# A token shift moved from copies into the address of x and y, with whole rounding, halved sums and new instruction lists

### What does this kernel compute?

```python
x = layernorm(x + attn(x))                # stage 1: one causal attention, 4 x 1024 x 128
def shift_tokens(t):                      # channels 64..127 come from the token before
    a, s = jnp.split(t, 2, -1)
    s = jnp.pad(s, ((0, 0), (1, 0), (0, 0)))[:, :-1]
    return jnp.concatenate([a, s], -1)
def ffn_layer(x, g, bln, W1, b1, W2, b2):
    mu = x.mean(-1, keepdims=True); var = ((x - mu) ** 2).mean(-1, keepdims=True)
    hg = ((x - mu) / jnp.sqrt(var + 1e-05) * g + bln) @ W1 + b1
    a, gate = jnp.split(hg, 2, -1)
    return a * jax.nn.gelu(gate, approximate=False) @ W2 + b2
for i in range(6):                        # stage 2: six layers, 16 heads of 64, window 32
    x = attn_layer(shift_tokens(x), Wqkv[i], q_scale[i], k_scale[i], Wo[i]) + x
    x = ffn_layer(shift_tokens(x), ...) + x
x = layernorm(x1 + x)                     # x1: what stage 1 gave
```

### Which lines change?

x and y are kept with rows 64 to 127 one column further right, so a plain read of all 128 rows is the shifted tensor. Writers of x and y that don't want the shift in their sources are done in two halves of 64 rows; the readers of the shifted tensor become one instruction. xr gets a buffer of its own. The lists of the four compute engines are put in a new order, with delays to match.

```diff
+        def shifted_half(buf, h, c, n):
+            return buf[h * DH:(h + 1) * DH, c + h:c + h + n]
...
                 def centre(f):
-                    cols = chunk_cols(f)[1]
-                    pe.wait_ge(ysh_ready, 2 * f + 2)
+                    c0, cols = chunk_cols(f)
+                    pe.wait_ge(y_done, 2 * last_tile(f) + 2)
                     take(pe, LN_BANK, (xr_ready, f + 1))
-                    nc.tensor.matmul(ps[:, LN_BANK, 0:cols], centre_w[:, :], ysh[:, 0:cols], start=True, stop=True).then_inc(centred, 1)
+                    nc.tensor.matmul(ps[:, LN_BANK, 0:cols], centre_w[:, :], yT[:, c0:c0 + cols], start=True, stop=True).then_inc(centred, 1)
...
                 def x_out(qt):
                     act.wait_ge(s1_xt, qt + 1)
-                    nc.scalar.copy(xT[:, PAD + qt * P:PAD + (qt + 1) * P], ps[:, 7, 0:P]).then_inc(s1_xtsb, 1)
+                    for h in range(2):
+                        nc.scalar.copy(shifted_half(xT, h, PAD + qt * P, P), ps[h * DH:(h + 1) * DH, 7, 0:P]).then_inc(s1_xtsb, 1)
...
-                    nc.scalar.copy(xs_hi[0:64, T % 2, :], xT[0:64, c:c + P]).then_inc(xhi_ready, 1)
-                    nc.scalar.copy(xs_hi[64:128, T % 2, :], xT[64:128, c - 1:c - 1 + P]).then_inc(xhi_ready, 1)
+                    nc.scalar.copy(xs_hi[:, T % 2, :], xT[:, c:c + P]).then_inc(xhi_ready, 1)
...
-                    nc.vector.tensor_tensor(xs_lo[0:64, T % 2, :], xT[0:64, c:c + P], xs_hi[0:64, T % 2, :], ALU.subtract).then_inc(xs_ready, 1)
-                    nc.vector.tensor_tensor(xs_lo[64:128, T % 2, :], xT[64:128, c - 1:c - 1 + P], xs_hi[64:128, T % 2, :],
-                                            ALU.subtract).then_inc(xs_ready, 1)
+                    nc.vector.tensor_tensor(xs_lo[:, T % 2, :], xT[:, c:c + P], xs_hi[:, T % 2, :], ALU.subtract).then_inc(xs_ready, 1)
...
                 def add_x(T):
-                    nc.vector.tensor_tensor(yT[:, o:o + P], ps[:, 1, 0:P], xT[:, o:o + P], ALU.add).then_inc(y_done, 1)
-                def shift(f):
-                    dve.wait_ge(y_done, last_tile(f) + 1)
-                    nc.vector.tensor_copy(ysh[0:64, 0:cols], yT[0:64, c0:c0 + cols]).then_inc(ysh_ready, 1)
-                    nc.vector.tensor_copy(ysh[64:128, 0:cols], yT[64:128, c0 - 1:c0 - 1 + cols]).then_inc(ysh_ready, 1)
+                    for h in range(2):
+                        nc.vector.tensor_tensor(shifted_half(yT, h, o, P), ps[h * DH:(h + 1) * DH, 1, 0:P], shifted_half(xT, h, o, P), ALU.add).then_inc(y_done, 1)
...
                 def add_y(f):
-                    nc.vector.scalar_tensor_tensor(out=xT[:, c0:c0 + cols], in0=ps[:, DOWN_BANK, 0:cols], scalar=vec[layer_of(f) % 2][:, 2:3],
-                                                   in1=yT[:, c0:c0 + cols], op0=ALU.add, op1=ALU.add).then_inc(x_done, 1)
+                    for h in range(2):
+                        x = shifted_half(xT, h, c0, cols) if layer_of(f) < LAYERS - 1 else xT[h * DH:(h + 1) * DH, c0:c0 + cols]
+                        nc.vector.scalar_tensor_tensor(out=x, in0=ps[h * DH:(h + 1) * DH, DOWN_BANK, 0:cols],
+                                                       scalar=vec[layer_of(f) % 2][h * DH:(h + 1) * DH, 2:3],
+                                                       in1=shifted_half(yT, h, c0, cols), op0=ALU.add, op1=ALU.add).then_inc(x_done, 1)
```

More of the change, by code:

```diff
@@ L69, in banks @@
             return ps[:, a:a + n, :].rearrange("p a c -> p (a c)")
-        xT = sb("xT", [P, PAD + TOKENS])
-        yT = sb("yT", [P, PAD + TOKENS])
+        xT = sb("xT", [P, PAD + TOKENS + 1])
+        yT = sb("yT", [P, PAD + TOKENS + 1])
         xnat = sb("xnat", [P, TOKENS])
@@ L118, in build @@
         rden = sb("rden", [P, 2, HEADS])
-        ysh = sb("ysh", [P, FCOLS])
+        xr = sb("xr", [P, FCOLS])
         xc = sb("xc", [P, FCOLS])
         sqc = sb("sqc", [P, FCOLS])
-        diag, xr = sqc, ysh
+        diag = sqc
         xn = sb("xn", [P, FCOLS])
@@ L178, in build @@
         wo_done, y_done = sem("wo_done"), sem("y_done")
-        ysh_ready, centred, xc_ready, sqc_ready = (sem(n) for n in ("ysh_ready", "centred", "xc_ready", "sqc_ready"))
+        centred, xc_ready, sqc_ready = (sem(n) for n in ("centred", "xc_ready", "sqc_ready"))
         var_done, var_ready, rstd_ready, diag_ready = (sem(n) for n in ("var_done", "var_ready", "rstd_ready", "diag_ready"))
@@ L318, in load_ff @@
         def load_ff(eng, l):
-            after(eng, x_done, NCH * l)
+            after(eng, x_done, 2 * NCH * l)
             eng.dma_start(w2[:, 0:2, :], rows("w2", l)[0:2 * P, :].rearrange("(j p) c -> p j c", p=P)).then_inc(ff_in, 16)
@@ L370, in build @@
         for bank, signal in ((0, s1_exp), (1, s1_exp), (2, s1_exp), (3, s1_exp), (4, s1_ptsb), (5, s1_ptsb), (6, s1_z), (7, s1_xtsb)):
-            bank_read[bank] = ((signal, TILES),)
+            bank_read[bank] = ((signal, 2 * TILES if signal is s1_xtsb else TILES),)
         def keys_of(qt):
@@ L434, in _ @@
                 nc.gpsimd.memset(mean_c[:, :], 1.0 / DIM).then_inc(pads, 1)
-                nc.gpsimd.memset(xT[:, 0:PAD], 0.0).then_inc(pads, 1)
-                nc.gpsimd.memset(yT[:, 0:PAD], 0.0).then_inc(pads, 1)
+                nc.gpsimd.memset(xT[:, 0:PAD + 1], 0.0).then_inc(pads, 1)
+                nc.gpsimd.memset(yT[:, 0:PAD + 1], 0.0).then_inc(pads, 1)
                 nc.gpsimd.memset(kpad[:, :, :, :], 0.0).then_inc(pads, 1)
@@ L504, in _ @@
                 for s in STEPS:
-                    at_chunk(s - 104, deviation)
-                    if s == 21:
+                    at_chunk(s - 105, deviation)
+                    at_tile(s - 106, norm_q)
+                    at_chunk(s - 186, last_deviation)
+                    at_tile(s - 106, scale_q)
+                    at_weights(s - 106, split_weights, K_PIECE)
+                    at_tile(s - 105, add_k)
+                    at_weights(s - 106, split_weights, Q_PIECE)
+                    at_weights(s - 105, split_weights, V_PIECE)
+                    if s == 2:
+                        keep_next(TILES - 2)
+                    at_weights(s - 106, split_weights, W1_PIECE)
+                    at_tile(s - 105, add_q)
+                    at_tile(s - 105, norm_k)
+                    if s == 22:
                         keep_next(TILES - 1)
@@ L509, in _ @@
                         keep(TILES - 3)
[L510 to L521, removed]
             @block.tensor
@@ L564, in turn_x @@
                     pe.wait_ge(s1_xn, qt + 1)
-                    after(pe, s1_xtsb, qt)
+                    after(pe, s1_xtsb, 2 * qt)
                     nc.tensor.transpose(ps[:, 7, 0:P], xn1[:, qt % 2, :], ident[:, :]).then_inc(s1_xt, 1)
@@ L630, in project_k @@
                 def project_k(T):
-                    pe.wait_ge(xs_ready, 2 * T + 2)
+                    pe.wait_ge(xs_ready, T + 1)
                     pe.wait_ge(w_split, PIECES * (T // TILES) + K_PIECE + 1)
@@ L691, in outputs @@
                 def outputs(T):
-                    take(pe, 1, (y_done, T + 1))
+                    take(pe, 1, (y_done, 2 * T + 2))
                     pe.wait_ge(wo_in, 16 * (T // TILES + 1))
@@ L739, in down @@
                     pe.wait_ge(hid_ready, 3 * f + 3)
-                    take(pe, DOWN_BANK, (x_done, f + 1))
+                    take(pe, DOWN_BANK, (x_done, 2 * f + 2))
                     for j, (c0, w) in enumerate(FCH):
@@ L748, in last_turn @@
                         tile, n = FF_CHUNKS[f % NCH]
-                        pe.wait_ge(x_done, f + 1)
+                        pe.wait_ge(x_done, 2 * f + 2)
                         bank = ring_bank["last", f] = 6 + len(ring_bank) % 2
@@ L757, in _ @@
                 for s in STEPS:
+                    at_tile(s - 52, turn_q, 0)
+                    at_tile(s - 52, turn_q, 1)
+                    if s == 31:
+                        turn_x(3)
+                    at_chunk(s - 55, last_turn)
+                    if s == 51:
+                        turn_x(4)
+                    at_chunk(s - 51, up, 0)
+                    at_chunk(s - 51, up, 1)
+                    if s == -2:
+                        last_probs()
+                    at_tile(s - 52, masks)
+                    at_tile(s - 53, turn_o, 0)
+                    at_tile(s - 53, turn_o, 1)
+                    at_tile(s - 52, scores, 0)
+                    at_chunk(s - 51, up, 2)
+                    at_tile(s - 53, outputs)
+                    at_tile(s - 52, lower, 0)
+                    at_chunk(s - 51, down)
+                    at_tile(s - 52, scores, 1)
+                    if s == 19:
+                        turn_x(2)
+                    at_tile(s - 51, values, 0)
+                    at_chunk(s - 50, centre)
+                    at_tile(s - 51, values, 1)
+                    at_tile(s - 52, lower, 1)
                     at_chunk(s - 50, variance)
@@ L762, in _ @@
                     at_chunk(s - 50, spread)
-                    if s == 50:
```

(114 more changed lines are left out.)

### What did one profiled run look like?

One profiled execution on the slowest core, in us unless ns is written; L12 is line 12 of the kernel. 1 busy time (PEld: TensorE's weight loads), 2 busy tenths in 40 slices (PEclk: granted clock), 3 DMA queues, 4 the chain that ended last, 5 costly groups with the idle time before them and its releaser, 6 DMA issues. The chain is left out here.

```text
span 618.6 us, 17540 instructions; the slowest of 8 cores (610.0 to 618.6 us)
## 1 busy us (share of the span) xinstructions
PE 569.6 (92%) x6675; PEld 472.6 (76%) x6675; DVE 496.0 (80%) x734; ACT 422.6 (68%) x732; POOL 459.8 (74%) x216
## 2 busy tenths in 40 slices
PE   5965899988999999999999999999999999999884
PEld 2654688867788878788878888788888788887673
DVE  0767989878898889898898888898988888988343
ACT  3624666856768768778858788867788777677531
POOL 7539998884888887897886888887987876876201
PEclk9987999997999999999999999999999999999985
DMA  8332343353333243433343443243332223221200
GB/s 232 97 86 56 101 99 91 86 114 80 91 88 99 78 116 102 120 76 100 80 117 95 109 104 88 76 121 109 90 99 71 71 68 79 63 71 45 70 2 21
DMA packets 34590, 55.09 MB, mean 89 GB/s; under 512 B 9806, under 2 KB 14156, under 8 KB 34508
## 3 DMA queue, kind: packets, MB, share of 16 engines
q1 hardware_dynamic: 31258, 50.45, 31.7%
q10 hardware_dynamic: 3250, 3.52, 2.0%
HBM read 22.14 MB, written 0.33 MB: 36 GB/s over the span
## 5 line engine op out<-in xcount | busy, mean ns | idle before, releaser
L1075 DVE TENSOR_TENSOR turn<-ps,rot 128x2048 f32<-128x2048 f32 x60 | 137.3, 2290 | 16.4 <-ACT sq L869 11.2
L472 POOL TENSOR_TENSOR rn<-ss,half 128x16 f32<-128x16 f32 x30 | 87.2, 2908 | 41.5 <-DVE ss L1105 41.3
L481 POOL TENSOR_TENSOR turn<-turn 128x1024 f32<-128x1024 f32 x30 | 72.7, 2423 | 27.0 <-DVE turn L1075 26.7
L477 POOL TENSOR_TENSOR rn<-ss,half 128x16 f32<-128x16 f32 x30 | 89.9, 2995 | 3.3 <-DVE ss L1109 3.3
L485 POOL TENSOR_TENSOR turn<-turn 128x1024 f32<-128x1024 f32 x30 | 71.4, 2379 | 19.1 <-DVE turn L1075 19.1
L892 ACT COPY kpad<-ps 64x512 f32<-64x512 f32 x120 | 69.7, 580 | 4.2 <-PE ps L601 2.0
L601 PE MATMUL ps<-ident,turn 128*128 128x128 f32 x480 | 67.8, 282 | 1.8 <-POOL turn L490 0.8
L601 PEld LDWEIGHTS ps<-ident,turn 128*128 128x128 f32 x480 | 54.9, 143 | 15.5 <-issue 7.1
L622 PE MATMUL ps<-wqk_lo,xs_hi 128*128 128x512 f32 x120 | 56.4, 470 | 7.5 <-DVE xs_lo L1057 7.5
L687 PE MATMUL ps<-vbd,pT 128*32 128x128 f32 x1920 | 60.3, 279 | 0.9 <-DVE ysh L1173 0.9
L687 PEld LDWEIGHTS ps<-vbd,pT 128*32 128x32 f32 x1920 | 52.1, 112 | 11.7 <-issue 11.7
(11 more groups left out here) (132 smaller groups left out, 1361.0 us busy)
## 6 DMA issues: line engine op xcount, KB each, us to landing
vbd<-vsb SPq DMA_DIRECT2D x480, 64.0 KB, 2.0
raw<-in_wqkv SPq DMA_DIRECT2D x18, 512.0 KB, 4.1
rot<-in_rot SPq DMA_DIRECT2D x6, 640.0 KB, 4.9
wo<-in_wo ACTq DMA_DIRECT2D x5, 512.0 KB, 3.5
raw<-in_w SPq DMA_DIRECT2D x6, 341.0 KB, 3.3
qk_sc<-in_qk_sc SPq DMA_DIRECT2D x6, 128.0 KB, 5.4
w<-in_w ACTq DMA_DIRECT2D x5, 128.0 KB
turn<-in_xT SPq DMA_DIRECT2D x1, 512.0 KB, 3.5
```

The source lines that it names most:

```text
L472: nc.gpsimd.tensor_tensor(rn[:, T % 2, 1, :], ss[:, T % 2, 1, :], half[:, :], ALU.pow).then_inc(k_norm, 1)
L477: nc.gpsimd.tensor_tensor(rn[:, T % 2, 0, :], ss[:, T % 2, 0, :], half[:, :], ALU.pow).then_inc(q_norm, 1)
L481: nc.gpsimd.tensor_tensor(by_half(t1[:, 1, :]), by_half(t1[:, 1, :]), by_half(t2[:, 1, :])[:, :, ::-1, :], ALU.add).then_inc(k_added, 1)
L1075: nc.vector.tensor_tensor(turn2[:, g, :, :].rearrange("p c (h d) -> p c h d", d=DH), src, table, ALU.mult).then_inc(done, 1)
```

### How long did it take before?

| | |
|---|---|
| Time, median of 3 runs | 620.78 us (618.42 to 621.78) |
| Profiled execution, its own time | 620.42 us |
| Its span, slowest core | 618.6 us |
| Spans of the 8 cores | 610.0 to 618.6 us |
| Granted TensorE clock of the cores, mean | 0.969 (the slowest core) to 0.983 |
| TensorE matmuls busy | 569.6 us (92%) |
| VectorE busy | 496.0 us (80%) |
| GpSimd busy | 459.8 us (74%) |
| ScalarE busy | 422.6 us (68%) |

### What was expected?

The prediction took TensorE to bound the kernel and summed 620.8 - 3 (shorter chains, new lists) - 3 (new lists at start and end) + 2 (parted scores) = 616.8, about 617 us, range 609 to 624 us.

### What happened to the run time?

Run time went up by 4.9%.

The change makes the kernel slower: 650.38 us (median of 4 runs, 649.91 at the lowest) against 619.97 us before, a ratio of 1.0487 with a 95% interval of 1.0455 to 1.0519. All eight cores of the profiled execution take 644.4 to 648.0 us, so it is no matter of one core.

The account below looks back on a forecast made before the run.

Parts of the forecast that it names:

- TensorE bounds the kernel: Between 200 and 300 us TensorE's matmuls are busy 98.36 of 100 us, VectorE 88.31, ScalarE 78.62; only TensorE's waiting can be won.
- The halved sums cost about what the whole ones save: On VectorE, add_x becomes two of about 292 ns, add_y two of 484 ns; xs_lo loses one of two 289 ns instructions.
- Shorter chains and new lists win 3 us between 100 and 570 us, and 3 us at the ends: TensorE's waits: 3 of 8 us won between 100 and 570 us, 3 us in the first 60 us and at the end.
- The parted scores cost 2 us: In TensorE's list outputs, lower 0 and down part scores 0 from scores 1, costing 0.07 x 30, 2 us.
- The way to the other side: VectorE or GpSimd chain ends late, e.g. scores 1's top: 0.3 us in 30 tiles, 626 us or more; slower chance 0.20.
- the term for the new lists: Shorter chains and new lists together: 3 us off TensorE's waits between 100 and 570 us, 3 us at start and end.
- a lone event: TensorE's wait for the diagonal, 4.3 us, nearly all in one event of 4.1 us; counted in the 8 us of waits.

### Why was the prediction wrong?

Forecast was 617 us (range 609 to 624), faster; measured was 650.38 us.

The main cause of the outcome is one line of ScalarE's new list: gain, which scales the normalised input and writes xn_hi and xn, stands behind the copies of k. xn then comes 0.6 us after VectorE has finished rotate_k, GpSimd's add_k (an addition of 128x1024) has started, and VectorE's xn_lo = xn - xn_hi does not proceed until add_k is through: 1964 ns instead of 412 for two tiles, 1738 instead of 284 for one. TensorE waits 28.5 us in 17 places for it. Putting that line back took the kernel from 650.38 to 618.13 us; keeping the line and only forbidding the overlap took it to 622.48 us; moving the line in the old kernel made that 660.96 us, from about 620.

By steps:

- *TensorE bounds the kernel.* Right, and VectorE had no slack on this path: 27.4 us more in xn_lo's records came with 26.8 us more of TensorE's waiting for it (28.5 us, where it was 1.7).
- *The halved sums cost about what the whole ones save.* Right: a 64-row add_x took 290 ns and a 64-row add_y 484 ns, like those of 128 rows.
- *Shorter chains and new lists win 3 us between 100 and 570 us, and 3 us at the ends.* With the storage alone and the old lists the kernel took 614.9 us, 1.2% less than before (0.8 to 1.6%), some 7 us: more than this sum gave to storage and lists together. With gain put back, the new lists on the new storage took 618.13 us, 3.2 us more than the old lists on it. In the profiles the new lists do save waiting, 6.8 us of TensorE's idle time, but their matmul records are 10.8 us longer.
- *The parted scores cost 2 us.* Too small as far as the records go: those of the score matmuls are 7.1 us longer where the scores are parted. What this costs in time is not settled, since with the scores side by side in the new lists the kernel took 639.88 us: VectorE's list is made for the parted ones.
- *The way to the other side is a chain through VectorE or GpSimd that ends too late, for instance the second maximum, 0.3 us in each of 30 tiles, 626 us or more.* A chain through VectorE did end too late, but another one, and by up to 1.8 us in 17 places.

The step that failed is the term for the new lists. The order in ScalarE's, VectorE's and GpSimd's lists was taken to matter only by what waits for what; that two instructions which then run at the same time can slow each other stood in the sum at nothing. Gain late by itself costs VectorE 0.6 us of idle time, which TensorE hardly feels (with the overlap forbidden, its wait for xn_lo is 1.5 us). What costs is the overlap: 1.7 us for each xn_lo, some 32 us of the kernel's time.

The old trace did have one such overlap. One wait of TensorE there, for the diagonal of the layer norm, lasted 4.1 us, and the prediction took it for a lone event to be partly won back. VectorE's and GpSimd's timeline in the kernel before:

```profile
137.61 1.49 DVE L348 TENSOR_TENSOR rot<-rot,qk_sc 128x1280 f32<-128x1280 f32 x1 [2.73 <-DMA qk_sc<-in_qk_sc]
139.02 2.12 DVE L1164 TENSOR_TENSOR sqc<-ident,rstd 128x256 f32<-128x256 f32 x1
```
```profile
138.66 2.19 POOL L490 TENSOR_TENSOR turn<-turn,rn 128x1024 f32<-128x1024 f32 x1
```

Two things make up this wait. VectorE first stood 2.73 us for a DMA ahead of the scaling of the table (L348). So the instruction for the diagonal (L1164), which has two sources in SBUF, began 0.36 us after a GpSimd multiplication with two such sources, and ended 0.29 us after it, at 141.14 against 140.85: it took 2.12 us, and its median is 0.43. Of the eight cores of that execution only this one has it, the slowest (618.6 us, the others 610.0 to 613.7). Read closely, it gave the price of a collision, about 1.7 us each, and the question for the new lists would have been how many of 18 chunks get one. In the new lists the scaling of the table runs some rounds later, and no core waits for that DMA.

The Trainium skill, page "SBUF — State Buffer", section "SBUF: two separate sides", calls the port pair that VectorE and GpSimd share "an exclusive lock, not a bandwidth split", taken by whichever starts first for its whole instruction, and names VectorE operations with two SBUF inputs among those that take it, against a GpSimd operation that reads SBUF. The end times above agree with that: xn_lo ends 0.28 to 0.29 us after add_k in the changed kernel, where it began 0.52 to 0.54 us after add_k's start, and in the old kernel with gain late, where it began 0.17 to 0.54 us after it. "For its whole instruction" does not hold for every GpSimd operation here; the power of 128x16 below is the exception.

### What carries over to other kernels?

When lists are reordered, check not only whether each input comes in time but which instructions of VectorE and GpSimd now begin side by side; for long additions and multiplications on GpSimd, see that VectorE's instructions with two SBUF sources go first or are held apart. Here the order was decided by 0.16 us, and one line of ScalarE's list turned it round. A single outlier in a group (its longest against its median) is worth a look at the timeline of the other engines before it is called noise. And a storage change and a reordering are best measured apart: the one was worth 1.2%, the other hid it under 5%.

### What did the runs show of the hardware?

VectorE was held up only in some kinds of overlap with GpSimd's additions, subtractions and multiplications (128x1024, 1.9 to 2.4 us). Instructions with two sources in SBUF waited for its end. So did the floor of the sums, a TENSOR_SCALAR of 128x16 with a single SBUF source, which takes 0.17 us and in the changed kernel took up to 1.43 us. From the timeline of VectorE and GpSimd there:

```profile
51.30 2.34 POOL L489 TENSOR_TENSOR turn<-turn 128x1024 f32<-128x1024 f32 x1
52.25 1.43 DVE L1107 TENSOR_SCALAR ss<-ss 128x16 f32<-128x16 f32 x1
```

It ended at 53.68, GpSimd's at 53.64. A held instruction ends after GpSimd's by its own usual duration less 0.13 to 0.15 us: the floor 0.03 us after it, xn_lo 0.15 us (of 0.28) and 0.28 us (of 0.41), and the scaling of the table 1.35 us (of 1.49), which took 3.10 us beside a subtraction of GpSimd. The rotations of 2.29 us, with one source in PSUM and one in SBUF, and the sums of one SBUF source over 128x1024 (1.21 us) kept their durations in every overlap with the same GpSimd adds.

The hold goes both ways, but not for all of GpSimd's instructions. add_k took 2.51 us instead of 2.37 where xn_lo was 0.16 us ahead of it. GpSimd's power of 128x16, 2.9 us long, did not hold VectorE up: the scaling of k (two SBUF sources, 1.21 us) and xs_lo (0.29 us) ran inside it at full speed all through. In the other order it was held itself, up to 3.9 us in the kernel before, when it began during the scaling of the table (two SBUF sources, 1.49 us).
